# Stage two's layer normalisations written on ScalarE instead of VectorE, with new orders of instructions

### Which function is being tuned?

```python
x = x + 0.5 * _L0_ffn_ref(_layernorm(x), ...)     # softmax attention with q and k of 16 heads
x = x + _L0_attn_ref(_layernorm(x), ...)          # masked softmax attention
x = x + 0.5 * _L0_ffn_ref(_layernorm(x), ...)
x = x + 0.5 * _L1_ffn_ref(_layernorm(x), ...)     # gate, up and down with FP4 blocks of 16
x = x + _L1_attn_ref(_layernorm(x), ...)          # linear attention with its own _ln, then an MLP
x = x + 0.5 * _L1_ffn_ref(_layernorm(x), ...)

def _L1_attn_ref(q_x, ...):
    xn = _ln(q_x, ln1_w, ln1_b)
    ...
    x = q_x + attn
    h = _ln(x, ln2_w, ln2_b)
    h = gelu(h @ fc_w + fc_b)
    return x + (h @ proj_w + proj_b)

def _L1_ffn_ref(x, w_gate, w_up, w_down):
    gate = fp4_linear(x, w_gate)
    y = fp4_linear(x, w_up)
    return fp4_linear(silu(gate) * y, w_down)     # fp4_linear rounds both sides to FP4 by blocks of 16
```

### What was edited?

The steps `q_apply` (units 1 to 5) and `l_apply` (units 0 to 2) go from VectorE to ScalarE, as an activation with a scale and a bias per token. VectorE computes the biases in new steps, `q_shift` and `shift:n.0`. The lists of both stages on all engines are ordered anew; those of stage one keep their steps, and the new ones of stage two are shown for three engines, with TensorE's left out.

```diff
...
 STAGE2_POOL = """
-    q_scale:1 divide_x:1 q_scale:2 scale_x:1 divide_h:0.0-1 scale_h:0.0 divide_h:0.2 scale_h:0.1 divide_h:0.3
-    divide_x:2 scale_h:0.2-3 divide_h:1.0-1 scale_x:2 scale_h:1.0 l_scale:0.1 scale_h:1.1 l_scale:0.0 divide_h:1.2-3
-    l_scale:1.0-1 scale_h:1.2-3 features:0.0-3 mult1:0.3 l_scale:2.0-1 mult1:0.1 mult2:0.3 mult2:0.1 features:1.0-1
-    den:0 divide:0 mult1:1.1 features:1.2-3 mult2:1.1 l_scale:0.2 mult1:1.3 den:1 divide:1 x_plus:0 mult2:1.3
+    q_scale:1 divide_x:1 q_scale:2 scale_x:1 divide_h:0.0-3 scale_h:0.0-1 divide_x:2 scale_h:0.2-3 divide_h:1.0-1
+    scale_x:2 scale_h:1.0-1 l_scale:0.1 l_scale:0.0 divide_h:1.2-3 l_scale:1.1 scale_h:1.2-3 features:0.0
+    l_scale:1.0 features:0.1-3 mult1:0.3 mult1:0.1 l_scale:2.1 mult2:0.3 mult2:0.1 features:1.0-1 den:0 mult1:1.1
+    divide:0 mult2:1.1 x_plus:0 l_scale:0.2 l_scale:2.0 features:1.2-3 den:1 mult1:1.3 divide:1 mult2:1.3
     l_scale:1.2 den:2 divide:2 x_plus:1 q_scale:3 l_scale:2.2 divide_x:3 x_plus:2 q_scale:4 scale_x:3 divide_x:4
-    q_scale:5 scale_x:4 divide_x:5 scale_x:5 divide_h:2.0-2 scale_h:2.0-1 divide_h:2.3 divide_h:3.0 scale_h:2.2
-    divide_h:3.1-2 scale_h:2.3 scale_h:3.0 divide_h:3.3 scale_h:3.1-3
+    q_scale:5 scale_x:4 divide_h:2.0 divide_x:5 divide_h:2.1-2 scale_x:5 scale_h:2.0 divide_h:2.3 divide_h:3.0
+    scale_h:2.1 divide_h:3.1 scale_h:2.2-3 divide_h:3.2-3 scale_h:3.0-3
 """
 STAGE2_ACT = """
-    silu:0.0 size_x:1 silu:0.1-3 magic:0.0 q_xT:1 magic:0.1 silu:1.0-1 magic:0.2-3 size_x:2 hT:0.0-3 magic:1.0-1
-    q_xT:2 silu:1.2-3 hT:1.0-1 z:0 magic:1.2 zT:0 magic:1.3 project:0.0-1 hT:1.2 project:0.2-3 hT:1.3 z:1 z:2 zT:1
-    project:1.0 zT:2 project:1.1-3 attT:0 z2:0 z2T:0 attT:1 gelu:0.0-3 z2:1 attT:2 z2T:1 gelu:1.0-2 z2:2 gelu:1.3
-    z2T:2 size_x:3 gelu:2.0-3 q_xT:3 size_x:4 silu:2.0-1 size_x:5 q_xT:4 silu:2.2-3 q_xT:5 magic:2.0-1 silu:3.0-1
-    magic:2.2 silu:3.2-3 magic:2.3 magic:3.0 hT:2.0-1 magic:3.1 hT:2.2 magic:3.2 hT:2.3 hT:3.0 magic:3.3 hT:3.1-3
+    q_apply:1 silu:0.0-1 size_x:1 silu:0.2-3 q_apply:2 magic:0.0 q_xT:1 magic:0.1-2 silu:1.0-1 magic:0.3 hT:0.0-1
+    size_x:2 hT:0.2-3 magic:1.0-1 q_xT:2 hT:1.0 silu:1.2-3 hT:1.1 z:0 l_apply:0 zT:0 magic:1.2-3 project:0.0-3
+    hT:1.2 z:1 hT:1.3 zT:1 l_apply:1 project:1.0 z:2 project:1.1 zT:2 project:1.2-3 attT:0 z2:0 z2T:0 l_apply:2
+    gelu:0.0-1 attT:1 gelu:0.2-3 z2:1 z2T:1 attT:2 gelu:1.0-1 q_apply:3 gelu:1.2-3 z2:2 z2T:2 size_x:3 gelu:2.0-3
+    q_apply:4 q_xT:3 size_x:4 silu:2.0-1 q_apply:5 q_xT:4 silu:2.2-3 size_x:5 magic:2.0 silu:3.0-1 magic:2.1 q_xT:5
+    magic:2.2-3 silu:3.2-3 magic:3.0 hT:2.0-1 magic:3.1 hT:2.2 magic:3.2 hT:2.3 magic:3.3 hT:3.0-3
 """
 STAGE2_DVE = """
-    q_stats:1 q_apply:1 scales_x:1 q_stats:2 h:0.0 round_x:1 h:0.1 h_max:0.0-1 h_over:0.0 q_apply:2 h_over:0.1
-    h_inv:0.0-1 h:0.2-3 h_max:0.2-3 h_shift:0.0 h_over:0.2-3 h_round:0.0 h_shift:0.1 h:1.0 h_inv:0.2 h_round:0.1
-    h_inv:0.3 h:1.1 h_max:1.0 scales_x:2 h_max:1.1 h_over:1.0-1 h_inv:1.0-1 h_shift:0.2-3 h_round:0.2-3 bias:0
-    round_x:2 q_x:0 h_shift:1.0-1 h_round:1.0 l_stats:0 h:1.2 h_round:1.1 h_max:1.2 h:1.3 h_max:1.3 h_over:1.2
-    shift:0.1 h_over:1.3 h_inv:1.2 operands:0 h_inv:1.3 q_x:1 l_apply:0 h_shift:1.2 l_stats:1 h_round:1.2
-    h_shift:1.3 l_apply:1 h_round:1.3 mult1:0.0 sum1:0.0 mult1:0.2 shift:1.1 q_x:2 sum1:0.2 l_stats:2 mult2:0.2
-    mult2:0.0 shift:2.1 sum1:0.3 sum2:0.0 sum1:0.1 sum2:0.3 sum2:0.2 sum2:0.1 mult1:1.0 invert:0 sum1:1.0-1 x1:0
-    x1_stats:0 mult2:1.0 shift:0.2 sum2:1.0-1 mult1:1.2 invert:1 sum1:1.2-3 mult2:1.2 sum2:1.2 x1:1 x1_stats:1
-    sum2:1.3 l_apply:2 shift:1.2 invert:2 l_x:0 q_stats:3 x1:2 x1_stats:2 q_apply:3 shift:2.2 scales_x:3 l_x:1
-    q_stats:4 round_x:3 q_apply:4 scales_x:4 l_x:2 q_stats:5 round_x:4 q_apply:5 scales_x:5 h:2.0-1 round_x:5
-    h_max:2.0-1 h_over:2.0-1 h_inv:2.0 h:2.2 h_inv:2.1 h_max:2.2 h:2.3 h_max:2.3 h_over:2.2 h_shift:2.0-1 h_over:2.3
-    h_inv:2.2 h_round:2.0-1 h_inv:2.3 h:3.0-1 h_max:3.0-1 h_over:3.0-1 h_shift:2.2 h_inv:3.0-1 h:3.2 h_round:2.2
-    h_max:3.2 h:3.3 h_max:3.3 h_over:3.2-3 h_shift:2.3 h_shift:3.0 h_inv:3.2-3 h_round:2.3 h_round:3.0 h_shift:3.1-2
-    h_round:3.1-2 q_x:3 h_shift:3.3 h_round:3.3 q_x:4 q_x:5
+    q_stats:1 q_shift:1 scales_x:1 q_stats:2 h:0.0-1 h_max:0.0 q_shift:2 round_x:1 h_over:0.0 h_max:0.1 h_inv:0.0
+    h_over:0.1 h:0.2 h_inv:0.1 h_max:0.2 h_over:0.2 h_inv:0.2 h:0.3 h_shift:0.0 h_max:0.3 h_over:0.3 h_shift:0.1
+    h_inv:0.3 h_round:0.0 h:1.0 h_round:0.1 scales_x:2 h_shift:0.2-3 h_max:1.0 h_round:0.2-3 h:1.1 h_over:1.0
+    h_inv:1.0 h_max:1.1 h_over:1.1 h_inv:1.1 round_x:2 h_shift:1.0 q_x:0 h_shift:1.1 h_round:1.0-1 l_stats:0 bias:0
+    shift:0.1 h:1.2-3 shift:0.0 h_max:1.2-3 h_over:1.2-3 operands:0 h_inv:1.2-3 q_x:1 l_stats:1 h_shift:1.2-3
+    h_round:1.2-3 shift:1.1 mult1:0.0 shift:1.0 mult1:0.2 sum1:0.2 q_x:2 sum1:0.0 sum1:0.3 l_stats:2 mult2:0.2
+    mult2:0.0 sum2:0.2 sum1:0.1 shift:2.1 sum2:0.3 sum2:0.0-1 invert:0 sum1:1.1 mult1:1.0 sum1:1.0 x1:0 x1_stats:0
+    sum2:1.1 shift:0.2 mult2:1.0 sum2:1.0 mult1:1.2 shift:2.0 invert:1 sum1:1.2-3 mult2:1.2 sum2:1.2 x1:1 x1_stats:1
+    sum2:1.3 shift:1.2 invert:2 l_x:0 q_stats:3 x1:2 q_shift:3 x1_stats:2 shift:2.2 scales_x:3 l_x:1 q_stats:4
+    round_x:3 q_shift:4 scales_x:4 l_x:2 q_stats:5 round_x:4 q_shift:5 h:2.0-1 h_max:2.0-1 h_over:2.0-1 h_inv:2.0-1
+    scales_x:5 h:2.2-3 h_max:2.2-3 h_shift:2.0 h_over:2.2-3 round_x:5 h_inv:2.2 h_round:2.0 h:3.0-1 h_max:3.0
+    h_inv:2.3 h_max:3.1 h_over:3.0-1 h_shift:2.1 h_inv:3.0-1 h_shift:2.2 h_round:2.1 h_shift:2.3 h_round:2.2-3
+    h:3.2-3 h_max:3.2 h_over:3.2 h_max:3.3 h_inv:3.2 h_over:3.3 h_shift:3.0 h_inv:3.3 h_shift:3.1 h_round:3.0-1
+    h_shift:3.2 q_x:3 h_round:3.2 h_shift:3.3 h_round:3.3 q_x:4 q_x:5
 """
...
 
     qx = {"x": x, "neg_half": neg_half}
-    for name, shape in (("bnst", [P, NT, 6]), ("mv", [P, NT, 2]), ("vare", [P, NT]), ("rstd", [P, NT]),
+    for name, shape in (("bnst", [P, NT, 6]), ("mv", [P, NT, 2]), ("vare", [P, NT]), ("rstd", [P, NT]), ("shift", [P, NT]),
                         ("amax", [P, XB, 1]), ("scale", [P, XB, 1]), ("over", [P, XB, 1]), ("inv", [P, XB, 1]),
                         ("T0", [P, SEQ])):
         qx[name] = ctx.enter_context(nc.sbuf_tensor(f"xq_{name}", shape, F32))
-    for name in ("stats_done", "bn_done", "vare_done", "rstd_done", "xn_done", "amax_done", "scale_done", "over_done",
+    for name in ("stats_done", "bn_done", "vare_done", "rstd_done", "shift_done", "xn_done", "amax_done", "scale_done", "over_done",
                  "inv_done", "divided", "magic", "shifted", "rounded", "quantised", "T_pe", "T_done"):
         qx[name] = ctx.enter_context(nc.semaphore(f"xq_{name}"))
     return qx
@@ -1445,6 +1446,23 @@
     for t in range(size(n)):
         dve.tensor_scalar(qx["xn"][:, t * D:(t + 1) * D], qx["x"][:, unit_cols(n, t)], qx["mv"][:, t, 0:1],
                           qx["rstd"][:, t:t + 1], ALU.subtract, ALU.mult).then_inc(qx["xn_done"], 1)
+
+
+def x_shift(dve, qx, n):
+
+    dve.wait_ge(qx["rstd_done"], n + 1)
+    dve.scalar_tensor_tensor(out=qx["shift"][:, 0:size(n)], in0=qx["mv"][:, 0:size(n), 0], scalar=-1.0,
+                             in1=qx["rstd"][:, 0:size(n)], op0=ALU.mult, op1=ALU.mult).then_inc(qx["shift_done"], 1)
+
+
+def x_apply(act, qx, n):
+
+    act.wait_ge(qx["shift_done"], n)
+    if n >= 1:
+        act.wait_ge(qx["divided"], n)
+    for t in range(size(n)):
+        act.activation(qx["xn"][:, t * D:(t + 1) * D], qx["x"][:, unit_cols(n, t)], ACT.Identity,
+                       bias=qx["shift"][:, t:t + 1], scale=qx["rstd"][:, t:t + 1]).then_inc(qx["xn_done"], 1)
 
 
 def x_scales(dve, qx, n):
...
 
+            def l_apply(n):
+
+                act.wait_ge(l_shift_done[0], n + 1)
+                for t in range(size(n)):
+                    act.activation(normed[:, unit_cols(n, t)], x[:, unit_cols(n, t)], ACT.Identity,
+                                   bias=l_shift[0][:, t:t + 1], scale=l_rstd[0][:, t:t + 1]).then_inc(applied[0], 1)
+
...
             for step, n, t in steps(STAGE2_ACT):
                 if step == "q_xT":
                     q_turned_x(n)
+                if step == "q_apply":
+                    x_apply(act, qx, n)
+                if step == "l_apply":
+                    l_apply(n)
                 if step == "size_x":
                     x_size(act, qx, n)
...
                 dve.wait_ge(q_x_updated, n + 1)
                 if n >= 1:
                     dve.wait_ge(l_shift_done[1], n)
+                    dve.wait_ge(l_shift_done[0], n)
                 l_stats(n, 0, lambda t: x[:, unit_cols(n, t)])
                 dve.tensor_scalar(l_vare[1][:, 0:size(n)], l_mv[0][:, 0:size(n), 1], 1 + EPS_LN, EPS_LN * EPS_LN,
...
                 dve.wait_ge(split_done, 4)
                 dve.tensor_copy(bparts[:, 2, :], brest[:, :]).then_inc(split_done, 1)
 
-            def l_apply(n):
-
-                dve.wait_ge(l_rstd_done[0], n + 1)
```

(55 more changed lines are left out.)

42 lines of the change are left out of this document (33 added, 9 removed).

### Where does the old version spend its time?

How to read it: one execution, slowest core, us unless ns; L and a number is a source line. 1 busy time by engine, 2 the same in 40 slices (tenths; PEclk the granted TensorE clock), 3 DMA queues, 4 the chain that set the end, 5 groups by cost and what they waited for, 6 DMA issues and landing times. The chain is left out here.

```text
span 457.3 us, 6874 instructions; the slowest of 8 cores (452.9 to 457.3 us)
## 1 busy us (share of the span) xinstructions
PE 350.0 (77%) x2019; PEld 157.7 (34%) x2019; DVE 389.2 (85%) x905; ACT 317.1 (69%) x813; POOL 167.9 (37%) x250
## 2 busy tenths in 40 slices
...
GB/s 122 133 155 155 149 53 1 1 2 149 151 3 3 125 136 44 44 108 154 0 0 138 164 2 1 1 1 17 52 2 1 1 0 0 0 1 1 0 1 47
DMA packets 18463, 24.20 MB, mean 53 GB/s; under 512 B 4055, under 2 KB 15706, under 8 KB 17562
## 3 DMA queue, kind: packets, MB, share of 16 engines
...
...
## 5 line engine op out<-in xcount | busy, mean ns | idle before, releaser
L625 ACT ACTIVATE exps<-ring,f_negmax 128x512 f32<-128x512 f32 x256 | 172.8, 792 | 4.0 <-DVE f_negmax L830 2.8
L830 DVE TENSOR_REDUCE f_negmax<-ring 128x1 f32<-128x512 f32 x256 | 157.0, 675 | 6.4 <-PE ring L1030 5.6
L1030 PE MATMUL ring<-qs,ks 125*128 125x512 bf16 x256 | 83.8, 393 | 23.4 <-ACT exps L625 17.1
L625 ACT ACTIVATION_READ_ACCUMULATOR exps<-ring,f_negmax 128x1 f32 x256 | 79.9, 312 | 0.0
L1043 PE MATMUL f_av<-exps,f_vs 128*32 128x512 f32 x512 | 67.2, 616 | 5.0 <-POOL f_vs L548 4.9
L548 POOL TENSOR_TENSOR f_vs<-f_v,f_inv 128x64 f32<-128x64 f32 x32 | 9.4, 294 | 141.6 <-DVE f_inv L837 141.6
L1030 PEld LDWEIGHTS ring<-qs,ks 125*128 125x128 bf16 x256 | 21.6, 97 | 108.3 <-ACT exps L625 89.4
L918 DVE TENSOR_REDUCE a_mx<-ring 128x1 f32<-128x384 f32 (+3 forms) x88 | 50.1, 631 | 2.8 <-PE ring L1061 2.5
L1059 PE MATMUL ring<-ks,qs 125*128 125x128 bf16 (+3 forms) x128 | 28.3, 301 | 1.2 <-DMA ks<-scratch_k 0.5
L1078 PE MATMUL ring<-qs,ks 128*128 128x512 bf16 (+3 forms) x128 | 23.3, 300 | 1.1 <-DVE f_bnst L842 0.7
L1061 PE MATMUL ring<-mask_qk,identb 128*128 128x128 bf16 (+2 forms) x88 | 21.5, 244 | 0.0
...
## 6 DMA issues: line engine op xcount, KB each, us to landing
...
```

Source lines behind the costliest of these rows:

```text
L625: act.activation(pt[q % NBUF][:, j, i * SEQ:(i + 1) * SEQ], bank("f_scores", n, r), ACT.Exp, bias=f_negmax[:, r % 16:r % 16 + 1], accum_ou ...
L830: dve.tensor_reduce(f_negmax[:, r % 16:r % 16 + 1], bank("f_scores", n, r), AX.X, ALU.max, negate=True).then_inc(f_max_done, 1)
L1030: pe.matmul(dst, ks[b][0:MROW, h, kb * P:(kb + 1) * P], qs[b][0:MROW, h, :], start=True, stop=True).then_inc(f_sc_pe, 1)
```

### How long did it take before?

| | |
|---|---|
| time, median of 3 runs | 459.75 us |
| the profiled execution: its own time, and its span | 458.98 us, 457.3 us |
| VectorE busy, of the whole span | 389.2 us (85%) |
| ScalarE | 317.1 us (69%) |
| GpSimd | 167.9 us (37%) |
| TensorE matmul | 350.0 us (77%) |
| VectorE and ScalarE from 320 to 380 us | 53.08 us (88%), 27.33 us (46%) |
| VectorE and ScalarE from 380 to 420 us | 28.78 us (72%), 14.68 us (37%) |
| VectorE and ScalarE from 420 to 450 us | 27.92 us (93%), 13.77 us (46%) |

### Did it help?

Change in run time: -1.8%.

The changed kernel takes 451.33 us (median of four, 450.62 to 451.66) against 459.66 us before: a ratio of 0.9822 with an interval of 0.9803 to 0.9841, or 8.2 us less. The profiled execution took 450.62 us and its span is 448.9 us.

The account below looks back on a forecast made before the run. VectorE was taken to bound stage two most of the way. The terms -4.4 (VectorE), +1.5 (longer chains) and -1.5 (order) gave -4.4 us, of which 4 us were taken as seen: 455.8 us, range 450.5 to 460.5.

Parts of the forecast that it names:

- the share of the collision that reaches the end: Before the attention's second normalisation: of 4.6 us for power and bias about 3 come back, half reaching the end, 1.5 us.
- The move: 20 normalisations from VectorE to ScalarE, eight small biases added on VectorE: net 4.4 us less there, before 1.5 us deducted.
- longer chains: Where a unit's normalisation stands alone on the chain, as starting the last feed-forward: about 0.7 us more, 1.5 us in all.
- The rest of the new order: New order outside the attention's second normalisation: no term of its own in the sum.
- That VectorE bounds stage two most of the way: Stage two, from about 317 us: VectorE busy 88% and 93% in the table's windows, so work leaving it should count.
- The price on VectorE: Stage two: 20 normalisations at 0.28 us each, about 5.6 us off; eight biases at 0.15 us, about 1.2 us added.
- The way to slower: Eight new biases exposed to GpSimd multiplies: three taking 2.57 us would add 7 us, to about 463 us; slower 0.18.
- Zero for stage one: Stage one's reordering was counted as bringing zero.

### Why the prediction had the direction and half of the size

Forecast were 455.8 us, within 450.5 to 460.5, and a gain of 4 us. Measured were 451.33 us, 8.2 us less. The direction was right and the time lies inside the range, but the gain is twice the forecast.

The gain has two main causes of about equal size. The first is a delay on the chain. Before the second normalisation of the attention (z), one bias of four columns on VectorE stood beside a large GpSimd multiply and took 2.57 us, and z could not start before it; it takes 0.15 us now, and from the start of the power on GpSimd to the start of z it is 1.29 us in place of 4.71. With that one place repaired alone, the old kernel took 456.19 us, 3.1 us less (2.0 to 4.2 by its interval), while VectorE's busy time in stage two fell by only 1.9 us; with the multiply put back behind the power in the changed kernel, it took 454.03 us, 2.5 us of the gain gone. The second cause is VectorE's time, which the 20 normalisations leave. With all new orders but the normalisations left on VectorE the kernel took 455.56 us, 4.4 us less than before, so the move brings the other 3.8 us, with some 1.4 us either way; it takes 6.5 us off VectorE in stage two (110.8 to 104.3 us, the mean of the cores). With the 20 normalisations done on VectorE a second time for nothing, the changed kernel took 456.37 us, 4.7 us of the gain gone.

Point by point:

- The step that failed is the share of the collision that reaches the end. The prediction counted 4.6 us for the power and the bias before the attention's second normalisation, expected 3 us of it back and only half of that, 1.5 us, at the end, "because other multiplies move into other places". Back came 3.42 us between power and z (4.71 to 1.29 us), and the repaired place alone brought 3.1 us at the end. Averaged over eight cores, the time from the attention's first sum to the first update of the tokens behind the MLP fell from 23.14 to 19.93 us in that run, and no later part gave it back. The term was 1.5 us and should have been 3.1; this is the largest part of the missing 4.2 us.
- Not all of the rest can be placed. The move was forecast at 2.9 us (4.4 of VectorE's time less 1.5 for longer chains) and brought 3.8, which the intervals do not tell apart. The rest of the new order was put at nothing, and 4.4 less 3.1 leaves 1.3 us for it, which is less than the two intervals together (about 1.5).
- That VectorE bounds stage two most of the way, so that work taken from it counts at the end: right in direction, but it counts only in part. Of the 9.3 us of useless work 4.7 us showed, and of the 6.5 us that the move takes off 3.8. The other long bias of the kernel before (2.56 us, at 365.52 us) fell to 0.15 us when the order alone was changed, and the time from the first FP4 layer's first update to the attention's first sum was hardly shorter (46.52 us before, 46.26 then).
- Longer chains, where ScalarE needs 1.65 us for four normalisations and VectorE needed 1.12: this is real where it was expected. At the start of the last feed-forward layer, from the start of the power to the maximum that waits for the normalised unit, it is 2.33 us in the kernel before (412.23 to 414.56) and 3.18 us in the changed kernel (405.64 to 408.82), 0.85 us more where about 0.7 was forecast. What all such places cost at the end is not shown. VectorE's waits for a normalised unit are 2.7 us in the changed kernel.
- The price on VectorE was read from undisturbed instructions: 5.6 us for the normalisations and 1.2 us for the new biases. In the trace of the kernel before the 20 took 7.4 us, several of them far above the median (the longest 1.10 us against 0.34). In the mean of the cores the move took 6.5 us net off VectorE where 4.4 were forecast, and 2.7 us of these do not show at the end where 1.5 were deducted: that 2.9 came out near 3.8 is in part luck.
- Order and move were added up as if each stood for itself. They do not: the move with the old lists, in one choice of places in ScalarE's list, took 463.70 us, 3.9 us slower than before, where under the new order it is 3.8 us faster. VectorE asked for a normalised unit before it was ready and waited 4.8 us in four places; that these waits are the whole of the loss is not shown.
- The way to slower, biases that stand beside GpSimd's multiplies again, did not come: the longest bias takes 0.74 us.
- Zero for stage one was right: with its old lists the changed kernel took 451.86 us, the same within the interval.

The Trainium skill, "SBUF — State Buffer", section "Who interferes with whom", says that a VectorE instruction with two SBUF inputs contends with a GpSimd instruction that reads SBUF, and that the ports they share are an exclusive lock. The trace agrees for the large multiply: with the multiply put back behind the power, the bias that started 0.09 us behind it took 2.53 us beside its 2.60. It does not agree for a short power: a bias that started between the start and the end of two powers took 0.15 us in the changed kernel, and the measurement decides. The same section says that a reduction on VectorE never contends; the trace agrees, with 1.34 to 1.35 us for all eight of the attention's reductions over 1152 columns in the changed kernel, beside GpSimd's multiplies and powers or not.

The Trainium skill, "Perfetto Trace Analysis", section "Optimizing Scalar/DVE Operations", says that moving some work to ScalarE may make sense where VectorE is saturated. The runs agree under an order made for it, 3.8 us less with the new lists, and not with the old ones, 3.9 us more in one choice of places.

What stays open: how much the move with the old lists would take with its best places in ScalarE's list; whether the new order brings anything beyond the repaired bias while the normalisations stay on VectorE (by the times 1.3 us, but by the mean end over eight cores the old kernel with the repaired bias alone is 1.0 us ahead, 448.19 against 449.19 us); and why the changed kernel loses 1.6 us over the MLP's other two updates (11.71 to 13.26 us), which the repaired bias alone does not (11.70).
